# Eight-core transformer block: reordered prologue, float32 weights and values in the first attention, latent weight splits among the expert fetches

**Trace summary.** One profiled execution on the slowest core, in us unless ns is written; L12 is line 12 of the kernel. 1 busy time (PEld: TensorE's weight loads), 2 busy tenths in 40 slices (PEclk: granted clock), 3 DMA queues, 4 the chain that ended last, 5 costly groups with the idle time before them and its releaser, 6 DMA issues.

```text
span 306.0 us, 6510 instructions; the slowest of 8 cores (298.2 to 306.0 us)
## 1 busy us (share of the span) xinstructions
PE 264.0 (86%) x2717; PEld 211.3 (69%) x2717; DVE 195.7 (64%) x384; ACT 116.9 (38%) x268; POOL 156.7 (51%) x171
## 2 busy tenths in 40 slices
PE   3898689597995999999989969889969479999992
PEld 2676544386894886789989937676737357888882
DVE  4598780869589266567998444886665872744442
ACT  2715030234252152344443344193133465653550
POOL 3364397199389363437997960133999940000000
PEclk9958959889798799999999999999989756999999
DMA  6993196096183066369868799900040000000001
GB/s 165 315 270 80 40 306 206 4 346 201 39 255 120 0 235 182 148 222 317 268 232 313 238 277 272 311 28 1 2 137 2 0 2 2 0 2 0 2 0 35
DMA packets 15122, 42.64 MB, mean 139 GB/s; under 512 B 1838, under 2 KB 8934, under 8 KB 11510
## 3 DMA queue, kind: packets, MB, share of 16 engines
q0 software_dynamic: 3456, 25.17, 25.2%
q1 hardware_dynamic: 11340, 16.93, 18.6%
q10 hardware_dynamic: 298, 0.14, 0.2%
HBM read 41.97 MB, written 0.26 MB: 138 GB/s over the span
## 4 chain that ended last, share of the span: by engine, by line
PE 69%; DVE 19%; issue 5%; ACT 5%; POOL 1%; DVEq 0%; POOLq 0%
PE banks L1094 17%; PE banks L1116 11%; PE banks L1246 7%; PE banks L1260 7%; PE banks L558 3%; PE banks L546 2%; DVE g_ws_lows L217 2%; PE banks L1814 2%; PE banks L1149 2%; PE banks L1530 2%; PE banks L1437 2%; PE banks L144 2%; DVE g_la_mx L1936 2%; DVE g_n_z L617 1%; DVE g_xa_pt L1618 1%
## 5 line engine op out<-in xcount | busy, mean ns | idle before, releaser
L217 POOL TENSOR_TENSOR g_ws_lows<-g_ws_raw 128x512 bf16<-128x512 f32 x80 | 87.1, 1123 | 11.2 <-DMA g_ws_raw<-in_L_xattn_Wkv 8.9
L195 POOL DMA_INDIRECT g_ws_raw<-in_L_ffn_W,g_ws_idx x24 | 33.1, 1378 | 48.9 <-PE banks L1094 27.5
L1094 PE MATMUL banks<-e_ztr,g_ws_raw 128*128 128x256 bf16 (+6 forms) x512 | 48.9, 248 | 3.3 <-DVE g_kv_v L580 3.3
L217 DVE TENSOR_TENSOR g_ws_lows<-g_ws_raw 128x2048 bf16<-128x2048 f32 x18 | 51.3, 2853 | 0.0
L1094 PEld LDWEIGHTS banks<-e_ztr,g_ws_raw 128*128 128x128 bf16 x512 | 43.4, 157 | 5.6 <-issue 3.7
L1185 DVE SCALAR_TENSOR_TENSOR banks<-banks,g_eb_col,g_e_acted 128x256 f32<-128x256 f32 (+6 forms) x64 | 19.6, 365 | 29.1 <-PE banks L1094 29.1
L1160 ACT ACTIVATE g_e_acted<-banks,g_eb_col 128x256 f32<-128x256 f32 (+6 forms) x64 | 19.7, 380 | 47.4 <-PE banks L1094 47.4
L1116 PE MATMUL banks<-g_ws_raw,g_e_hg 128*128 128x256 bf16 (+5 forms) x176 | 27.5, 284 | 3.7 <-DVE g_e_hg L1191 2.4
L1094 PE MATMUL banks<-e_ztr,g_ws_lows 128*128 128x256 bf16 (+6 forms) x256 | 27.3, 244 | 0.0
L1284 DVE TENSOR_TENSOR g_e_hg<-banks,g_e_hg 128x512 bf16<-128x512 f32 x16 | 11.1, 691 | 21.6 <-ACT g_e_hg L1279 21.6
L1116 PEld LDWEIGHTS banks<-g_ws_raw,g_e_hg 128*128 128x128 bf16 (+5 forms) x176 | 17.7, 106 | 10.0 <-DVE g_e_hg L1191 2.7
(11 more groups left out here) (334 smaller groups left out, 482.6 us busy)
## 6 DMA issues: line engine op xcount, KB each, us to landing
g_ws_raw<-in_L_ffn_w SPq DMA_DIRECT2D x16, 512.0 KB, 9.1
g_ws_raw<-in_L_xattn_Wkv SPq DMA_DIRECT2D x4, 1024.0 KB, 13.2
g_ws_raw<-in_L_xattn_Wq SPq DMA_DIRECT2D x1, 1024.0 KB, 7.5
g_ws_raw<-in_L_xattn_Wout SPq DMA_DIRECT2D x1, 1024.0 KB, 9.8
dp_ctx<-in_ctx SPq DMA_DIRECT2D x1, 512.0 KB, 5.4
g_ws_raw<-in_L_ffn_W,g_ws_idx POOLq DMA_INDIRECT x24, 8.7
g_sh_x<-in_x SPq DMA_DIRECT2D x1, 256.0 KB, 2.8
dp_win<-in_L_xattn_W_in SPq DMA_DIRECT2D x1, 256.0 KB, 6.2
```

The source lines that it names most:

```text
L195: pool.indirect_dma_start(out=self.raw[:, i % self.SLOTS, :], out_offset=None, in_=self.tables[which], in_offset=bass.IndirectOffsetOnAxis ...
L217: eng.tensor_tensor(self.lows[:, i % self.SLOTS, cols], self.raw[:, i % self.SLOTS, cols], self.tops(i)[:, cols], ALU.subtract).then_inc(s ...
L1094: mm = pe.matmul(self.S.ps[:, bank, i * cap:(i + 1) * cap], self.stream.part(chunk, wp, KD)[:, k, m:HID0:self.TILES], self.ztr[:, r % 2, a ...
```

**Old kernel.**

- time, median of 3: 308.21 us (306.42 to 308.48)
- profiled execution, its own time: 308.04 us
- its span on the slowest core (core 1): 306.0 us
- spans of the cores: 298.2 to 306.0 us
- busy: PE, PEld, DVE, ACT, POOL: 264.0, 211.3, 195.7, 116.9, 156.7 us

**Reference program.**

```python
def _layernorm(x, axis=-1, eps=1e-05):
    m = jnp.mean(x, axis=axis, keepdims=True)
    v = jnp.var(x, axis=axis, keepdims=True)
    return (x - m) / jnp.sqrt(v + eps)
...
# x: (16, 128, 256); ctx_2048: (16, 128, 512)
# _L0_ffn_ref: gate_logits = x @ Wg + bg; two experts of 8 for a token, weights by softmax;
# each expert (x @ W0 + b0) * silu(x @ W1 + b1) @ W2 + b2, hidden width 1024
def _L1_xattn_ref(x, context, Wq, Wkv, null_kv, Wout, ln_scale, ln_bias):
    q = _split_heads(x @ Wq)                      # 16 heads of 64
    k, v = jnp.split(context @ Wkv, 2, axis=-1)   # each (b, 128, 1024)
    # a null key and a null value stand ahead of the 128 of the context
    sim = jnp.einsum('bhid,bhjd->bhij', q * scale, k)
    attn = jax.nn.softmax(sim, axis=-1)
    out = jnp.einsum('bhij,bhjd->bhid', attn, v)
    out = out.transpose(0, 2, 1, 3).reshape(b, -1, INNER)
    out = jnp.einsum('bnf,fd->bnd', out, Wout)
    ...  # layer norm with ln_scale and ln_bias
...
x = x + jnp.tanh(g_xattn[0]) * _L0_xattn_ref(_layernorm(x), ctx_2048, mask_BxS2_if0, ...)
x = x + jnp.tanh(g_ffn[0]) * _L0_ffn_ref(_layernorm(x), ...)
x = x + jnp.tanh(g_xattn[1]) * _L1_xattn_ref(_layernorm(x), ctx_2048, ...)
x = x + jnp.tanh(g_ffn[1]) * _L1_ffn_ref(_layernorm(x), ...)
return x
```

**Change tried.**

- Prologue, TensorE: `fan` (scales, gates) and the turned weights stand ahead of the turned context; the fillers ahead of `products` go from 6 to 2; a third key chunk and 3 fillers stand ahead of `n0.turn`; the high parts of the values' products stand ahead of the last key pass, and each value bank's low pass behind it.
- Prologue, VectorE: the router's constants move ahead of the context's scales, `picks` ahead of `scale_weights`. The split of the expert biases goes from GpSimd to ScalarE and VectorE, and GpSimd has nothing between its two weight splits and the fetches.
- GpSimd, latent weights: the nine pieces that stood among fetches 0 to 11 stand behind fetch 7 and later; two splits of the last experts move ahead of and behind the null values; it waits for `n2` ahead of the rest.
- First experts: `slot_weights` and the turned gate weights come a tile later, the dispatch of some ranks and the turned places too, and the combination of each rank but the last one tile later.
- First attention: the exponentials and the values are kept in float32 (one matmul a head instead of three), a column of ones with the values gives the row sums, ScalarE computes each exponential once, VectorE's low parts go, and the outputs are turned and normalised half by half.
- Latent attention: more fillers, the scores of the two entries further apart, the turned scores of the first entry together. Its bfloat16 weights now lie in the float32 tile of the first attention.

```diff
...
@@ -267,9 +267,9 @@
         self.pick = c.sb("pick", [P, NT, P])
         self.cg = c.sb("cg", [P, NT, D])
         self.s_len, self.s_win, self.s_ctx, self.s_scales, self.s_rows = (c.sem(n) for n in ("len", "win", "ctx", "scales", "rows"))
-        self.by_dve = Steps(c, "by_dve", "row lensf hot var step z0 z1 decay cg wTs pick")
-        self.by_act = Steps(c, "by_act", "root0 ssq0 ssq1 root1 decay ztc gres")
-        self.by_pe = Steps(c, "by_pe", "spread lengths hits scales steps zt wT fan out")
+        self.by_dve = Steps(c, "by_dve", "row lensf hot var step z0 z1 decay cg pick wTs")
+        self.by_act = Steps(c, "by_act", "root0 ssq0 ssq1 root1 decay gres ztc")
+        self.by_pe = Steps(c, "by_pe", "spread lengths hits scales steps fan zt wT out")
 
     def load(self, sp):
         A, S = self.A, self.S
@@ -393,6 +393,8 @@
         for b in range(NT):
             out = self.S.ps[:, self.PRODB, b * D:(b + 1) * D]
             pe.matmul(out, self.pick[:, b, :], self.cg[:, b, :], start=True, stop=False)
+            if b == 0:
+                self.by_dve.wait(pe, "wTs")
             for k in range(KD):
                 mm = pe.matmul(out, self.zT[:, b, k * P:k * P + P], self.winT[:, k, :], start=False, stop=(k == KD - 1))
...
@@ -549,17 +551,18 @@
                 if k == KC - 1 and n == 2 and m % 2 == 1:
                     mm.then_inc(self.s_keys, 1)
 
-    def values(self, pe, q):
-        b, h, n = q // 2, q % 2, 0
-        if q >= 2:
+    def values(self, pe, q, low):
+
+        b, h = q // 2, q % 2
+        if q >= 2 and not low:
             pe.wait_ge(self.s_klo, q - 1)
-        for wp, ap in PASSES:
-            for k in range(KC):
+        for n, (wp, ap) in enumerate(PASSES):
+            for k in range(KC if (wp == 1) == low else 0):
                 mm = pe.matmul(self.S.ps[:, self.VBANKS[q], :], self.ctxT[:, ap, k, b * P:b * P + P],
                                self.stream.part(Stream.KV + k, wp, 1)[:, 0, INNER + h * HALF:INNER + (h + 1) * HALF],
-                               start=(n == 0), stop=(n == 3 * KC - 1))
-                n += 1
-        mm.then_inc(self.s_vals, 1)
+                               start=(n == 0 and k == 0), stop=(n == 2 and k == KC - 1), skip_group_check=True)
+        if low:
+            mm.then_inc(self.s_vals, 1)
 
     def keys_high(self, act, q):
         act.wait_ge(self.s_keys, q + 1)
@@ -570,14 +573,11 @@
         dve.tensor_tensor(self.kt[:, 1, 2 * q:2 * q + 2, :], self.bank(q, 2), self.kt[:, 0, 2 * q:2 * q + 2, :],
                           ALU.subtract).then_inc(self.s_klo, 1)
 
-    def values_high(self, act, q):
+    def copy_values(self, act, q):
+        heads = slice((q % 2) * XHEADS // 2, (q % 2 + 1) * XHEADS // 2)
         act.wait_ge(self.s_vals, q + 1)
-        act.activation(self.v[:, 0, q // 2, (q % 2) * HALF:(q % 2 + 1) * HALF], self.S.ps[:, self.VBANKS[q], :], ACT.Copy).then_inc(self.s_vhi, 1)
-
-    def values_low(self, dve, q):
-        cols = slice((q % 2) * HALF, (q % 2 + 1) * HALF)
-        dve.wait_ge(self.s_vhi, q + 1)
-        dve.tensor_tensor(self.v[:, 1, q // 2, cols], self.S.ps[:, self.VBANKS[q], :], self.v[:, 0, q // 2, cols], ALU.subtract).then_inc(self.s_vlo, 1)
+        act.activation(self.v[:, q // 2, heads, 0:XDH], self.S.ps[:, self.VBANKS[q], :].rearrange("p (h d) -> p h d", d=XDH), ACT.Copy
+                       ).then_inc(self.s_v, 1)
 
 
 class Norm:
...
@@ -1330,13 +1330,15 @@
         mm = pe.transpose(self.S.ps[:, bank, self.at[2]:self.at[3]], self.rows[1][:, :], self.S.ident[0:n, 0:n])
         mm.then_inc(self.s_turned, 1)
 
-    def split(self, pool, spare):
-
-        self.parts.extend(spare[:, a * HID0:(a + 1) * HID0] for a in range(2))
-        pool.wait_ge(self.s_rows, 16 * len(self.sources))
-        pool.tensor_copy(self.parts[0][0:2 * E, :], self.rows[0][:, :]).then_inc(self.s_split, 1)
-        pool.wait_ge(self.s_split, 1)
-        pool.tensor_tensor(self.parts[1][0:2 * E, :], self.rows[0][:, :], self.parts[0][0:2 * E, :], ALU.subtract).then_inc(self.s_split, 1)
+    def high(self, act):
+
+        act.wait_ge(self.s_rows, 16 * len(self.sources))
+        act.activation(self.parts[0][0:2 * E, :], self.rows[0][:, :], ACT.Copy).then_inc(self.s_split, 1)
+
+    def low(self, dve):
+
+        dve.wait_ge(self.s_split, 1)
+        dve.tensor_tensor(self.parts[1][0:2 * E, :], self.rows[0][:, :], self.parts[0][0:2 * E, :], ALU.subtract).then_inc(self.s_split, 1)
 
     def columns(self, act, bank):
         act.wait_ge(self.s_turned, 1)
...
@@ -1475,7 +1477,7 @@
     def turned_scores(self, pe, b, half):
 
         pe.wait_ge(self.s_nmxT, b + 1)
-        pe.wait_ge(self.s_sel, 3)
+        pe.wait_ge(self.s_sel, 4)
         for m in range(4 * half, 4 * half + 4):
             for n in range(len(PASSES) + 1):
                 for p in range(2):
@@ -1490,33 +1492,31 @@
             if m % 4 == 3:
                 mm.then_inc(self.s_st, 1)
 
+    def weighted(self, b, half):
+
+        return self.S.ps[:, 4 * b + 2 * half:4 * b + 2 * half + 2, 0:4 * (XDH + 1)].rearrange("p k (h d) -> p k h d", d=XDH + 1)
+
     def values(self, pe, b, half):
 
-        pe.wait_ge(self.s_tl, 4 * b + 2 * half + 2)
-        if half == 1:
-            for m in range(MI):
-                for p in range(2):
-                    for ap in range(2):
-                        at = p * MI + m
-                        mm = pe.matmul(self.S.ps[:, 4 * b + 2, at:at + 1], self.pt[:, b, ap, 2 * (m // 4) + p, (m % 4) * P:(m % 4 + 1) * P],
-                                       self.S.ones[:, 0:1], start=(ap == 0), stop=(ap == 1))
-            mm.then_inc(self.s_pv, 1)
-        for m in range(4 * half, 4 * half + 4):
-            for p in range(2):
+        pe.wait_ge(self.s_ex, 4 * b + 2 * half + 2)
+        for p in range(2):
+            for m in range(4 * half, 4 * half + 4):
                 h = 2 * m + p
-                for n, (wp, ap) in enumerate(PASSES):
-                    mm = pe.matmul(self.S.ps[:, 4 * b + half, (h % 8) * XDH:(h % 8 + 1) * XDH],
-                                   self.pt[:, b, ap, 2 * half + p, (m % 4) * P:(m % 4 + 1) * P],
-                                   self.kv.v[:, wp, b, h * XDH:(h + 1) * XDH], start=(n == 0), stop=(n == 2))
+                mm = pe.matmul(self.S.ps[:, 4 * b + h // 4, (h % 4) * (XDH + 1):(h % 4 + 1) * (XDH + 1)],
+                               self.pt[:, b, 2 * half + p, (m % 4) * P:(m % 4 + 1) * P], self.kv.v[:, b, h, :], start=True, stop=True)
         mm.then_inc(self.s_pv, 1)
 
     def turn_outputs(self, pe, b):
+
         for m in range(MI):
+            if m % 4 == 0:
+                pe.wait_ge(self.s_add, 2 * b + m // 4 + 1)
+                self.S.keep_clock(pe, 4 * b + m // 4, 2)
             if m == 4 and b == NT - 1:
                 pe.wait_ge(self.s_add, 2 * NT + 1)
             elif m % 4 == 0:
                 pe.wait_ge(self.s_o, 2 * b + m // 4 + 1)
-            mm = pe.transpose(self.S.ps[:, 4 * b + 2 + m // 4, (m % 4) * P:(m % 4 + 1) * P], self.o[:, b, m * P:m * P + P], self.S.ident[:, :])
+            mm = pe.transpose(self.S.ps[:, 4 * b + m // 4, (m % 4) * P:(m % 4 + 1) * P], self.o[:, b, m * P:m * P + P], self.S.ident[:, :])
             if m % 4 == 3:
                 mm.then_inc(self.s_ot, 1)
 
...
@@ -1547,15 +1547,12 @@
     def exps(self, act, b, half):
         act.wait_ge(self.s_st, 2 * b + half + 1)
         for q in (2 * half, 2 * half + 1):
-            bank = self.S.ps[:, 4 * b + q, :]
-            if (b, q) != self.ON_VECTOR:
-                act.activation(self.pt[:, b, 0, q, :], bank, ACT.Exp, scale=self.SCALE)
-            act.activation(bank, bank, ACT.Exp, scale=self.SCALE).then_inc(self.s_ex, 1)
+            act.activation(self.pt[:, b, q, :], self.S.ps[:, 4 * b + q, :], ACT.Exp, scale=self.SCALE).then_inc(self.s_ex, 1)
 
...
@@ -1610,39 +1607,30 @@
         dve.tensor_tensor(self.dn[:, b, :, :], heads[:, :, 0:MI], self.nnull[:, b, :, :].rearrange("p m q -> p q m"),
                           ALU.subtract).then_inc(self.s_dn, 1)
 
-    def exps_low(self, dve, b, half):
-        for q in (2 * half, 2 * half + 1):
-            dve.wait_ge(self.s_ex, 4 * b + q + 1)
-            if (b, q) == self.ON_VECTOR:
-                self.S.link(dve.tensor_copy(self.pt[:, b, 0, q, :], self.S.ps[:, 4 * b + q, :]))
-            dve.tensor_tensor(self.pt[:, b, 1, q, :], self.S.ps[:, 4 * b + q, :], self.pt[:, b, 0, q, :], ALU.subtract).then_inc(self.s_tl, 1)
-
-    def normalise(self, dve, b):
+    def normalise(self, dve, b, half):
         link = self.S.link
-        dve.wait_ge(self.s_pv, 3 * b + 2)
+        dve.wait_ge(self.s_pv, 2 * b + half + 1)
         dve.wait_ge(self.s_pn, b + 1)
-        link(dve.tensor_tensor(self.rsum[:, b, :, :], self.S.ps[:, 4 * b + 2, 0:XHEADS].rearrange("p (q m) -> p q m", q=2),
-                               self.pn[:, b, :, :], ALU.add))
-        link(dve.reciprocal(self.rsum[:, b, :, :], self.rsum[:, b, :, :]))
```

(157 more changed lines are left out.)

52 lines of the change are left out of this document (28 added, 24 removed).

**Effect.** Run time went down by 6.2%.

| | before | after |
|---|---|---|
| time, median | 307.39 us (4 runs) | 291.93 us (4 runs, 287.34 to 298.76) |
| ratio to before | | 0.9375, 95% interval 0.9291 to 0.9459 |
| span of the profiled execution | 306.0 us | 287.2 us |
| mean granted clock, by core | 0.914 to 0.931 | 0.967 to 0.984 |

In two of the four runs of the kernel after, one die ran at a lower clock; the ratio leaves them out, and 289.1 and 287.34 us are the other two. The gain is 6.25%, about 19 us.

What follows compares the result with a forecast made beforehand. One chain through the whole program sets the time, with early savings kept only if TensorE, not weight fetches, bounds the expert stage. Gains of 5.5 + 2.5 + 2 = 10 us, less about 1.5, gave 299.7 us, range 293.5 to 305.5.

Steps and rivals of the forecast that it cites:

- the waits behind the gate: Prologue: TensorE waits 3.6 us for a VectorE split and 3.3 us for the values' low part; 4 of 6.9 us gained.
- the experts: Experts' stage: about 1.5 us lost to splits of the latent weights that now stand among the experts' fetches.
- The first weight fetch: Prologue: 1 us gained by taking the bias split off GpSimd, another 1 us from the earlier pick and scales.
- the 12 us assumed: Behind the index: the first four fetches, 1 MB each, need about 12 us at the peak of 346 GB/s.
- The 0.71 at 40 to 50 us before: Behind the gate: TensorE's granted clock falls to 0.71 where it is busy without a pause.
- The first attention: First attention: low parts of the exponentials and row sums leave the chain, float32 products start earlier; 2.5 us gained.
- The term of the count: First attention: the float32 products cost about 32 x 0.13 = 4.2 us, priced by the float32 group of eight.
- The second residual and the latent attention: About 1 us gained from GpSimd silent through the second residual, another 1 us from fuller clock and less ScalarE idle.
- The rival of 312 us: Experts: four latent splits ahead of the twelfth fetch delay weights by 7 us, ending at 312 us; slower had chance 0.05.

**Why the prediction was wrong.**

**The measured cause.** The kernel became 19 us faster (ratio 0.9375) because the first expert's up product starts 12.4 us earlier, at 46.7 us in place of 59.0, and because the experts' stage behind it takes 6.0 us less, 114.5 in place of 120.5.

- The first up product came at 59.0 us before. With the attention part alone, which drops the low part of the values, it came at 54.5 us; with the prologue's old order put back into the kernel after, whose GpSimd has neither the bias split ahead of the fetches nor the latent splits behind the fourth, at 52.7 us; in the kernel after at 46.7 us. So the low part of the values is worth 4.6 us, GpSimd's silence under the old order 1.8 us, and the order 6.0 us.
- In time, the attention part alone made the kernel before 5.7 us faster. The prologue's order alone put back made the kernel after about 8 us slower (295.8 and 296.1 us, against 287.3 and 289.1), and the latent splits and the experts' schedule both put back made it about 6 us slower (295.23 us). The three add up to about the 19; how the parts act together was not measured otherwise.
- In the experts' stage TensorE's idle time fell from 9.4 to 6.7 us and its busy time, on the same products, from 111.2 to 108.5 us (medians of the cores); the lost clock of the stage fell from 6.0 to 2.6 us. So the gain is about half waits and half clock.

**The direction was right, the size was half.** 299.7 us was forecast, a gain of 8.5 us, and the range ended at 293.5; the gain is more than twice that. The two terms that missed most are the waits behind the gate (4 us of gain forecast, 9.4 measured) and the experts (1.5 us of loss forecast, 6.0 of gain measured).

1. *The first weight fetch, 2 us forecast, 2.9 us measured.* The fetch was to come earlier because VectorE's normalisation goes faster once GpSimd does not split the biases beside it, and by an earlier pick and scales. On the slowest core the normalisation fell from 1440 to 408 ns an instruction, as forecast. The reading of one core stood for all, though: on three of the eight cores before, the two instructions took 0.8 to 1.1 us already, and their fetches came at 34.1 to 34.6 us, against 34.6 to 37.5 us on the other five. Nor was it this part alone that made the fetch early: with the bias split alone back on GpSimd the fetch stayed at 31.7 us, because the rows of the biases land at 23.3 us, behind the earlier normalisation; with the prologue's order alone back it came at 32.3 us, since GpSimd was silent. Either one brings most of it, and both old, it is 34.6 us. The Trainium skill, "SBUF — State Buffer", section "SBUF: two separate sides", says that VectorE and GpSimd share one pair of ports as an exclusive lock, which a VectorE operation with two SBUF inputs also needs against a GpSimd operation that reads SBUF, and that the other side blocks for the whole instruction. By that rule the traces agree where two weight splits meet: VectorE's takes 2.27 us alone; on core 4 of the kernel after it starts at 75.77 us, GpSimd's four end at 78.94 us, and it takes 5.34 us, so it ends 2.2 us behind them.

2. *The two waits behind the gate, 4 of 6.9 us forecast: this is the step that failed first.* TensorE stood 3.6 us for a weight split and 3.3 us for the low part of the values. The stretch from the fetch to the first up product shrank by 9.4 us, from 24.3 to 14.8 us. The forecast held 3 us back for two reasons, and both were wrong. The weights were not the limit: the first four tiles took longer than the 12 us assumed (on core 4 the fetches start at 31.4 us and land at 37.1 to 48.2 us), but the first up product started at 46.2 us, before the last of them had landed, and TensorE waited for no weight before 53.5 us. And the clock was read the wrong way round. The 0.71 at 40 to 50 us before was put down to TensorE being busy without a pause; the finer stretches show full clock while it worked (34 to 36 us), then 3 us of idle, then 0.50 from 39 to 44 us. In the kernel after, with the gaps filled by value products, no core is below full clock ahead of its first up product; before, the cores lost 6.0 us there (median). So the wait cost its 3.6 us and also the slow work behind it. How much of it is the clock alone was not separated: fillers of no use in the gaps of the kernel before, and no other change, took the lost clock ahead of the first up product from 6.0 to 1.7 us and gave 304.02 us, 2.6 us less (ratio 0.9916), but they also made the first fetch 1.2 us later.

3. *The first attention, -2.5 us forecast, +1.1 us measured* (+0.5 core by core). Low parts and row sums were to go from the chain, for float32 products counted as 32 and priced at 0.13 us, 4.2 us. The price was taken from the eight rows of the gate's logits, which are only four matmuls of the program (two entries by two halves): a float32 matmul stands as two rows. 32 matmuls are 64 rows at 0.114 us, 7.29 us on the chain. That is what the low parts and row sums had cost there: from the first turned score to the first turned output it took 12.6 us before and 12.7 us after. The term of the count was wrong by a factor of two. What the float32 values did bring lies elsewhere, in the prologue: 4.6 us at the first up product, with no low part of the values to make. So the attention part alone was 5.7 us faster than before, though its attention stage was no shorter.

4. *The second residual and the latent attention, -2 us forecast, -3.5 us measured* (1.5 and 2.0). GpSimd silent through the second residual was to give 1 us, and a fuller clock with less idle of ScalarE in the latent attention another. This was taken as a whole and not tested in parts. The clock in the latent stage rose (8.8 us lost before between the start of the latent projection and the gate's logits, 3.4 us after), but only 2.0 us of time came of it. On the chain of the kernel after, ScalarE's exponentials fill 223.75 to 231.5 us, and a faster TensorE shortens nothing there.

5. *The experts, +1.5 us forecast, -6.0 us measured.* The splits of the latent weights, moved from behind the fourth fetch to among later ones, were priced as a delay of those fetches. The delay is there: the twelfth fetch is issued at 95.5 us after, and at 91.0 us with the splits back at their old places (medians). But behind it no wait of TensorE in the stage is longer than 1.4 us, and with the splits back the stage took longer, 117.9 us against 114.5. With them back TensorE waited 3.1 to 4.2 us for GpSimd's low part of the third weight tile, against 1.4 to 2.5 us. Old splits and old schedule together gave 120.8 us, and the wait ahead of the first combination returned: VectorE's result for it queues behind a weight split that takes 6.70 us beside GpSimd's work. That wait is 3.3 to 4.7 us on six of eight cores before and on none after. The old schedule alone gave 113.1 us as the median, but one core had the wait, 3.7 us, and took 123.0 us. The new schedule shortens this wait more than it removes it: seven of eight cores after stand 2.7 us behind the same split, ahead of a down product. The rival of 312 us (weights late by 7 us) named this stage and had the sign wrong.

The stage's gain does not come from the prologue's order: with that order put back the stage took 112.4 us, though it started 6 us later. There the wait of 2.7 us behind the weight split is on three cores of eight, in place of seven. Why was not tested.

Two stretches had no term in the forecast. Between the last combination and the first query product the kernel after takes 1.3 us more. The two normalising instructions of that stretch took 0.41 us each on all eight cores before; after, the first takes 1.14 to 1.36 us, beside a weight split of GpSimd that has moved there. And the last stage, behind the latent gate's logits, is 1.0 us shorter.

**What to carry to other kernels.**

Price a wait on TensorE as the idle time plus the slow matmuls that follow it, and look at the granted clock in stretches of 1 to 5 us with what the engine did ahead of each fall: a mean over 10 us can't tell whether work or idleness brought it down. Fill such gaps with work that has to be done anyway (here products for a later stage) rather than with fillers, which gave 2.6 us where the order gave about 8. Where a change alters two parts that bear on the same wait, undoing either alone can show little (here 2 us, and one core of eight); undo both. And look at each core: a wait that only one core has can set the time.
